# Combining the routed rows: sixteen buffers, a third row weighted by ScalarE and added by GpSimd, deviations in pairs

**Profiler page.** How to read it: one execution, slowest core, us unless ns; L and a number is a source line. 1 busy time by engine, 2 the same in 40 slices (tenths; PEclk the granted TensorE clock), 3 DMA queues, 4 the chain that set the end, 5 groups by cost and what they waited for, 6 DMA issues and landing times.

```text
span 526.7 us, 11867 instructions
## 1 busy us (share of the span) xinstructions
PE 430.2 (82%) x3676; PEld 406.4 (77%) x3676; DVE 347.3 (66%) x1087; ACT 279.7 (53%) x691; POOL 265.2 (50%) x383
## 2 busy tenths in 40 slices
PE   4788999998989999959769898989999999991000
PEld 4787899898989898849668898978999999980000
DVE  3835364747475565759465487789888888857671
ACT  1336362636364443523444587887778888871220
POOL 4103121263634343464545257868878888863441
PEclk9899999999999999986888799999999999996555
DMA  8702415161424323199991345322223333104550
GB/s 313 249 2 94 146 31 180 31 214 58 159 90 135 134 91 122 44 302 346 329 304 63 92 117 141 96 67 73 82 80 102 87 97 95 33 23 133 152 149 23
DMA packets 36954, 66.90 MB, mean 127 GB/s; under 512 B 5836, under 2 KB 24074, under 8 KB 36654
## 3 DMA queue, kind: packets, MB, share of 16 engines
q1 hardware_dynamic: 29502, 47.06, 29.8%
q0 software_dynamic: 5280, 11.12, 5.9%
q10 hardware_dynamic: 2112, 7.96, 3.8%
HBM read 45.42 MB, written 23.77 MB: 131 GB/s over the span
## 4 chain that ended last, share of the span: by engine, by line
PE 46%; issue 14%; POOL 11%; DVE 9%; DMA 9%; ACT 6%; SPq 2%; POOLq 0%; DVEq 0%; ACTq 0%
POOL routed L637 7%; PE p_qkv L1303 7%; PE p_o L1338 6%; DMA ycomb<-routed 6%; PE p_qkv L1311 5%; PE p_qkv L1464 5%; PE p_row L1267 5%; PE p_o L1331 5%; PE p_o L1486 4%; ACT kT L738 3%; POOL ve L627 2%; PE p_row L1420 2%; PE p_lg L1353 2%; PE p_scb L1320 2%; DVE acc L1142 2%
## 5 line engine op out<-in xcount | busy, mean ns | idle before, releaser
L637 POOL DMA_INDIRECT routed<-ysb,didx x62 | 77.6, 1251 | 15.3 <-issue 13.5
L1486 PE MATMUL p_o<-W,gT 128*128 (+1 forms) x420 | 80.8, 329 | 0.0
L1464 PE MATMUL p_qkv<-W,XH 128*128 (+1 forms) x234 | 75.6, 378 | 0.4 <-issue 0.3
L802 ACT ACTIVATE gT<-p_scb,lnc 128x128 f32<-128x128 f32 x186 | 71.3, 459 | 1.0 <-PE p_scb L1471 1.0
L1303 PE MATMUL p_qkv<-h0hi,wqkv 128*128 128x256 f32 x288 | 60.9, 292 | 9.6 <-issue 6.0
L1486 PEld LDWEIGHTS p_o<-W,gT 128*128 128x128 f32 x420 | 67.6, 192 | 0.0
L1303 PEld LDWEIGHTS p_qkv<-h0hi,wqkv 128*128 128x128 f32 x288 | 49.2, 195 | 11.1 <-issue 10.3
L786 ACT ACTIVATE g<-p_qkv 128x384 f32<-128x384 f32 x78 | 38.3, 491 | 35.1 <-PE p_qkv L1464 34.9
L622 POOL DMA_INDIRECT slots<-acc,idx x48 | 48.7, 1014 | 13.1 <-issue 11.9
L1464 PE MATMUL p_qkv<-W,XL 128*128 (+3 forms) x156 | 54.6, 350 | 0.0
L1303 PE MATMUL p_qkv<-h0lo,wqkv 128*128 128x256 f32 x192 | 51.9, 287 | 0.0
(11 more groups left out here) (171 smaller groups left out, 988.9 us busy)
## 6 DMA issues: line engine op xcount, KB each, us to landing
xg<-slots SPq DMA_DIRECT2D x62, 130.0 KB
kept<-W ACTq DMA_DIRECT2D x13, 576.0 KB, 6.1
W<-kept SPq DMA_DIRECT2D x13, 576.0 KB, 9.0
xin<-in_patches SPq DMA_DIRECT2D x16, 384.0 KB, 4.9
w1raw<-in_fc_w SPq DMA_DIRECT2D x16, 384.0 KB, 3.5
W<-in_fc_w SPq DMA_DIRECT2D x16, 288.0 KB, 9.2
ycomb<-routed SPq DMA_DIRECT2D x16, 288.0 KB, 3.1
slots<-in_spare SPq DMA_DIRECT2D x15, 130.0 KB, 2.5
```

Source lines behind the costliest of these rows:

```text
L637: pool.indirect_dma_start(Y, bass.IndirectOffsetOnAxis(ap=didx[i % NDI][:, 0:1], axis=0), ysb[i % NY][:, :], None, bounds_check=TRASH - 1, ...
L802: last = act.activation(gT[n % 2][:, cols], p_g[:, cols], ACT.Identity, bias=b, scale=w)
L1464: mm = pe.matmul(p_h[h_bank(n)], x, m, start=(k == 0), stop=(k == len(terms) - 1))
L1486: mm = pe.matmul(y, gT[n % 2][:, f * P:(f + 1) * P], c[:, f, :], start=(f == 0 and not last_shared), stop=(f == FC - 1))
```

**Starting point.**

- median of 3 runs: 527.87 us (526.68 to 528.11)
- profiled execution: 528.58 us, its span 526.7 us
- PE (TensorE matmul) busy: 430.2 us, 82% of the span
- VectorE (DVE): 347.3 us, 66%
- ScalarE (ACT): 279.7 us, 53%
- GpSimd (POOL): 265.2 us, 50%
- DMA `ycomb<-routed`: 16 issues of 288.0 KB, median 3.1 us to landing
- DMA `out<-acc`: 16 issues of 96.0 KB, median 1.6 us to landing

**Reference program.**

```python
topv, topi = jax.lax.top_k(probs, K_ROUTE)            # K_ROUTE = 3
combine = combine.at[arange(T)[:, None], topi].add(topv)
combine = combine.at[:, :K_SHARED].add(1.0)
...
y = jnp.einsum('eth,ehd->etd', h, fc2_w) + fc2_b[:, None, :]
out = jnp.einsum('te,etd->td', combine, y)
...
h = _layernorm(h + ffn(h))       # (x - m) / sqrt(v + 1e-5), over 192 elements
```

**Change tried.**

`ycomb` becomes one tensor with a place for each of the 16 token tiles, laid over the first-layer weights of experts 3 and up, which are no longer needed then. SyncE issues all 16 loads first and then waits for the tiles and stores them. Loads 0 and 1 have a semaphore each, later ones share one in pairs. The third weighted row is made by ScalarE (in place, scaled by the weight) and added to `acc` by GpSimd ahead of VectorE, which adds the other two. GpSimd computes deviations and shifts for two tiles at a time in four operations. ScalarE scales tile j and, in the same turn of its loop, normalises tile j-4.

```diff
 HEAD = 12
 SEQUENCE = [("s", j) for j in range(HEAD)] + [("r", i) for i in range(NR)] + [("s", j) for j in range(HEAD, NT)]
 NS = len(SEQUENCE)
-NX, NY, NC, NGB, NDI = 4, 3, 2, 3, 9
+NX, NY, NGB, NDI = 4, 3, 3, 9
 PREPS = [0] + list(range(3, E)) + [2, 1]
 KB = H + 2
 LOW, TAKEN = -1e30, -2e30
...
     return 0 if n < 8 else 1 if n < HEAD + 4 or n % 2 else 2
+def load_of(j):
+    return j if j < 2 else j // 2 + 1
 def y_before(n):
...
         past = [sb(f"past{b}", [P, 2]) for b in range(2)]
         didx = [sb(f"didx{b}", [P, 1], U32) for b in range(NDI)]
         taken = over(stage_at, stage_end)
-        ycomb = [taken(f"ycomb{b}", [P, ROUTE, D]) for b in range(NC)]
         crows = taken("crows", [P, 8, D])
         combT = taken("combT", [P, 2, P])
         st2 = taken("st2", [P, NT, 6])
         mv2 = taken("mv2", [P, NT, 2])
         ve2 = taken("ve2", [P, NT])
         rs2 = taken("rs2", [P, NT])
+        less2 = taken("less2", [P, NT])
         shift2 = taken("shift2", [P, NT])
+        after = over(w1_at + 3 * 4 * F * 4, w2_at)
+        ycomb = after("ycomb", [P, NT, ROUTE, D])
         XG = nc.dram_tensor("slots", [SLOTS, AW], F32).ap()
         Y = nc.dram_tensor("routed", [TRASH + P, D], F32).ap()
...
         s_combs = sem("s_combs")
         s_init = sem("s_init")
         s_initd = sem("s_initd")
-        s_yl = [sem(f"s_yl{b}") for b in range(NC)]
+        s_yl = [sem(f"s_yl{q}") for q in range(NT // 2 + 1)]
+        s_third = sem("s_third")
+        s_scaled = sem("s_scaled")
         s_f = sem("s_f")
         s_fp = sem("s_fp")
         s_fin = sem("s_fin")
...
             for b in range(NY):
                 sp.wait_ge(s_ysc[b], 16 * len(range(b, NR, NY)))
             for j in range(NT):
-                b = j % NC
-                need(sp, s_f, 5 * (j - NC) + 3 if j >= NC else 0)
-                sp.dma_start(ycomb[b][:, :, :], Y[0:TRASH, :].rearrange("(k t p) d -> t p k d", k=ROUTE, p=P)[j]) \
-                    .then_inc(s_yl[b], 16)
-                if j >= NC:
-                    sp.wait_ge(s_fin, j - NC + 1)
-                    sp.dma_start(out[(j - NC) * P:(j - NC + 1) * P, :], acc[:, j - NC, 0:D]).then_inc(s_out, 16)
-            for j in range(NT - NC, NT):
+                sp.dma_start(ycomb[:, j, :, :], Y[0:TRASH, :].rearrange("(k t p) d -> t p k d", k=ROUTE, p=P)[j]) \
+                    .then_inc(s_yl[load_of(j)], 16)
+            for j in range(NT):
                 sp.wait_ge(s_fin, j + 1)
                 sp.dma_start(out[j * P:(j + 1) * P, :], acc[:, j, 0:D]).then_inc(s_out, 16)
             sp.wait_ge(s_out, 16 * NT)
...
                 if 0 <= it + 1 < NS:
                     deviation(it + 1)
-            def final_deviation(j):
-                pool.wait_ge(s_f, 5 * (j + 1))
-                pool.tensor_scalar(ve2[:, j:j + 1], mv2[:, j, 1:2], EPS, None, ALU.add).then_inc(s_fp, 1)
-                pool.wait_ge(s_fp, 3 * j + 1)
-                pool.tensor_tensor(rs2[:, j:j + 1], ve2[:, j:j + 1], half[:, 0:1], ALU.pow).then_inc(s_fp, 1)
-                pool.wait_ge(s_fp, 3 * j + 2)
-                pool.tensor_scalar(shift2[:, j:j + 1], mv2[:, j, 0:1], rs2[:, j:j + 1], -1.0, ALU.mult, ALU.mult) \
-                    .then_inc(s_fp, 1)
+            def add_third(j):
+                pool.wait_ge(s_scaled, j + 1)
+                if j == 0:
+                    pool.wait_ge(s_initd, HEAD // 2)
+                    pool.wait_ge(s_ya, NT)
+                pool.tensor_tensor(acc[:, j, 0:D], ycomb[:, j, 2, :], acc[:, j, 0:D], ALU.add).then_inc(s_third, 1)
+            def final_deviation(m):
+                two = slice(2 * m, 2 * m + 2)
+                pool.wait_ge(s_f, 8 * (m + 1))
+                pool.tensor_scalar(less2[:, two], mv2[:, two, 0], -1.0, None, ALU.mult)
+                pool.tensor_scalar(ve2[:, two], mv2[:, two, 1], EPS, None, ALU.add).then_inc(s_fp, 1)
+                pool.wait_ge(s_fp, 3 * m + 1)
+                pool.tensor_tensor(rs2[:, two], ve2[:, two], half[:, 0:2], ALU.pow).then_inc(s_fp, 1)
+                pool.wait_ge(s_fp, 3 * m + 2)
+                pool.tensor_tensor(shift2[:, two], less2[:, two], rs2[:, two], ALU.mult).then_inc(s_fp, 1)
             pool.wait_ge(s_packl, 3)
             pool.wait_ge(s_bo, 16)
...
                     pool.tensor_tensor(crows[:, :, :], b2[:, :].unsqueeze(1).to_broadcast([P, 8, D]),
                                        rowmask.unsqueeze(2).to_broadcast([P, 8, D]), ALU.mult).then_inc(s_crow, 1)
             for j in range(NT):
-                final_deviation(j)
+                add_third(j)
+                if j % 2 and j > 2:
+                    final_deviation(j // 2 - 1)
+            final_deviation(NT // 2 - 1)
         @block.scalar
         def _(act):
...
                 if it == CONST_AT + 1:
                     act.wait_ge(s_combt, 1)
                     act.copy(combT[:, :, :], p_k[:, 0:2 * P].rearrange("p (c n) -> p c n", c=2)).then_inc(s_combs, 1)
-            for j in range(NT):
-                act.wait_ge(s_fp, 3 * (j + 1))
-                act.activation(acc[:, j, 0:D], acc[:, j, 0:D], ACT.Identity, bias=shift2[:, j:j + 1],
-                               scale=rs2[:, j:j + 1]).then_inc(s_fin, 1)
+            for j in range(NT + 4):
+                if j < NT:
+                    act.wait_ge(s_yl[load_of(j)], 16 if j < 2 else 32)
+                    act.activation(ycomb[:, j, 2, :], ycomb[:, j, 2, :], ACT.Identity, scale=wk[:, j, 2:3]) \
+                        .then_inc(s_scaled, 1)
+                if j >= 4:
+                    act.wait_ge(s_fp, 3 * ((j - 4) // 2 + 1))
+                    act.activation(acc[:, j - 4, 0:D], acc[:, j - 4, 0:D], ACT.Identity, bias=shift2[:, j - 4:j - 3],
+                                   scale=rs2[:, j - 4:j - 3]).then_inc(s_fin, 1)
         @block.vector
         def _(dve):
...
                                   acc[:, 2 * j:2 * j + 2, 0:D], ALU.add).then_inc(s_initd, 1)
             def combine(j):
-                b = j % NC
-                dve.wait_ge(s_yl[b], 16 * (j // NC + 1))
-                if j == 0:
-                    dve.wait_ge(s_initd, HEAD // 2)
-                    dve.wait_ge(s_ya, NT)
-                for k in range(ROUTE):
-                    dve.scalar_tensor_tensor(out=acc[:, j, 0:D], in0=ycomb[b][:, k, :], scalar=wk[:, j, k:k + 1],
+                dve.wait_ge(s_third, j + 1)
+                for k in range(ROUTE - 1):
+                    dve.scalar_tensor_tensor(out=acc[:, j, 0:D], in0=ycomb[:, j, k, :], scalar=wk[:, j, k:k + 1],
                                              in1=acc[:, j, 0:D], op0=ALU.mult, op1=ALU.add).then_inc(s_f, 1)
-                    dve.wait_ge(s_f, 5 * j + k + 1)
+                    dve.wait_ge(s_f, 4 * j + k + 1)
                 dve.bn_stats(st2[:, j, :], acc[:, j, 0:D]).then_inc(s_f, 1)
-                dve.wait_ge(s_f, 5 * j + 4)
+                dve.wait_ge(s_f, 4 * j + 3)
                 dve.bn_aggr(mv2[:, j, :], st2[:, j, :]).then_inc(s_f, 1)
             for b in range(2):
```

**Outcome.** New time over old: 0.9739, so faster.

The changed kernel took 513.66 us (median; 512.05 to 517.55), the kernel before 527.27 us beside it. The ratio is 0.9739, 95% interval 0.9704 to 0.9775: faster by about 13.6 us. The profiled execution took 515.09 us, its span was 513.2 us.

A forecast was written before the change was run, and what follows sets the result against it. Loads waiting for two buffers were taken to bound the last stage; first deviations near 481.4 us, six periods of 3.6 us and the tail end it at 506.0, 12 us before 517.96, so 527.87 becomes 516.0 us, range 511.5 to 519.5.

The forecast's parts named there:

- What bounded the stage: Last stage: loads of the routed rows bound it, 46.8% of the chain from 462 us, each waiting for one of two buffers.
- VectorE's share: Last stage, weighted additions: VectorE loses one of three, leaving about 1.4 us a tile, 2.8 us a pair.
- GpSimd's share: Last stage: two additions of about 0.6 us each and four small operations, about 1.7 us with gaps: 3.0 us a pair.
- ScalarE's order: Last stage: a pair's second scale stands behind a normalisation, adding some 0.6 us; 3.6 us a pair taken.
- six periods: Last stage: six pairs of tiles at 3.6 us each, bringing 503.0 us.
- The first deviations: Start of the last stage: they end near 481.4 us, as tiles 2 and 3 wait for a shared semaphore.
- The last pair of deviations: End of the last stage: GpSimd's final deviations, forecast to end at 504.7 us.
- the two normalisations: End of the last stage: ScalarE's final two normalisations, forecast to end at 506.0 us.
- The other side: Slower case, chance 0.02: GpSimd's operations half as long again, handovers adding 0.5 us each, over 5.5 us a pair, near 529 us.

**Why the prediction was right.**

**The main cause** is that the loads of the routed rows no longer wait, neither for one of two buffers nor, in SyncE's queue, behind the store of an earlier tile. With this part of the change alone the kernel took 517.1 us, and its last stage lasted 31.7 us instead of 42.6: 10.9 of the 13.4 us that the whole change takes out of the stage. The forecast was 516.0 us, range 511.5 to 519.5; measured were 513.66 us against 527.27 us, ratio 0.9739 (0.9704 to 0.9775).

**What bounded the stage.** The prediction said: the loads, by their 46.8% of the chain of waits, since each waits for one of two buffers. They were the bound, but the reason was half told. With sixteen buffers and the queue's order kept, the kernel took 527.2 us, ratio 0.9994 (0.9973 to 1.0014): a load stood behind a store that waited for its tile's normalisation, and three tiles took 7.3 to 7.7 us. The trace of the kernel before showed it: 9 of its 14 waiting loads were issued within 0.05 us of the end of a store's issue (the load at 488.04 us after the store at 487.64, 0.35 us long), and 5 when VectorE had freed the buffer. The sum did not suffer, because the change mends both; the reason given would not have told that both had to be mended. A reader who had taken the buffers alone for the cause would have given away the whole gain. What the queue's order is worth with two buffers was not tried; estimated from the trace of before, a loop held by the buffers alone takes 2.2 us a tile, against 2.5 before and 1.8 with nothing in the way.

**VectorE's share.** About 1.4 us a tile with one addition fewer: measured 1.37 us where GpSimd was not adding (480.16 to 481.53), 1.76 us where it was (489.26 to 491.02). The forecast had no such term. It cost little within a period, where GpSimd and ScalarE set the pace and VectorE had 0.12 us to spare in 3.26, but it shows at the start and at the end of the stage, as told below.

**GpSimd's share.** Forecast 3.0 us a pair; measured 2.8: two additions of 0.59 us and 1.53 us for the four small operations (487.11 to 488.64), and a short gap. The additions were guessed well by half of the 128x384 one and a fixed cost (0.6). The small ones came 0.2 us below the guess, as the shift took 0.20 us and the others 0.23.

**ScalarE's order.** The prediction added 0.6 us a pair, because the odd tile's scaling stands behind a normalisation. That wait is there in every period, as GpSimd's only idle time: 0.46 us. It was less because scaling takes 0.44 us, not the 0.55 of a normalisation, and starts 0.45 us after the start of the normalisation ahead of it (485.46 to 485.91), not 0.55. These two terms make the period 3.26 instead of 3.6 us, or 2.1 us over six periods.

**How the terms add up.** The last normalisation ended at 504.90 us, where 506.0 was forecast: 1.1 us early, as the balance of misses on both sides. The first deviations ended 0.75 us late (482.15 against 481.4): they waited for VectorE, whose first tiles met GpSimd's additions (two of its additions took 0.74 and 0.64 us, where 0.42 is usual), and not, as the prediction said, for tiles 2 and 3, which GpSimd had added by 480.08 us, while VectorE's second tile was done at 480.24. The six periods took 2.1 us less. The last pair of deviations came 2.2 us after the one before it (501.69 to 503.89) and not 1.7, again waiting for VectorE, and the two normalisations took 1.0 instead of 1.3 us. The rest of the 2.3 us between 516.0 and 513.66 does not lie in the stage: the profiled execution took 515.09 us, 1.4 us above the median. So the misses in part cancelled, and that the time came out closer than its parts is partly luck.

**What the order was worth.** ScalarE's order set the period, but hardly the time. With both scalings put first the wait was gone and the kernel took 513.8 us, not to be told from 513.66; the period fell to 3.02 us, where neither VectorE nor GpSimd has a gap. An idle time of 0.46 us in the chain was worth 0.24, since VectorE had so little to spare.

**The rest of the change** is worth 2.5 us of stage (31.68 to 29.17), and only as a whole. With the third row moved but one deviation a tile, the kernel took 522.6 us: GpSimd needed 2.25 us a tile and was never idle, and the stage lasted 37.8 us, 6 us more than with the third row left on VectorE. With the third row moved in two buffers and the old order of loads and stores, it took 540.6 us, ratio 1.0233 (1.0194 to 1.0271): VectorE was waiting for loads, so the work taken off it saved nothing, and the way round to the next load grew, since each tile's deviation, and behind it its store and the next load, now stood behind the following tile's addition on GpSimd. An order without that was not tried. The prediction priced the parts together and would not have told this. What the pairs would bring beside the loads ahead, without the third row, was not tried; VectorE had no gap there, so little is to be expected.

**The other side.** The prediction saw the kernel at 529 us if a pair took over 5.5 us. The longest period measured with the loads ahead was 4.5 us a pair (one deviation a tile), and that kernel was still 5 us faster than before (522.59 against 527.66 us).

**What to carry to other kernels.**

Ask of a waiting load not only whether its buffer is free but what stands ahead of it in its queue: a store that waits for the end of the pipeline closes the loop again, and here sixteen free buffers changed nothing (ratio 0.9994) until the loads went first. Take the waits away before the work: the same addition moved off VectorE was part of a gain where the loads were ahead, and the kernel lost 13 us with it where they were not. See what an engine that gets new work can lose: here GpSimd's third row (2 x 0.59 us a pair) paid only together with the paired deviations.

**What the hardware showed that was not expected.**

VectorE's weighted addition of 128x192, with both tensors in SBUF, took up to 0.78 us beside an addition of GpSimd, where it took at most 0.42 in the kernel before. In that kernel the same line reads (shortest, median and longest ns):

```profile
L1142 DVE SCALAR_TENSOR_TENSOR acc<-ycomb,wk,acc x48: 386/419/420, 475.9 to 515.0; 128x192 f32<-128x192 f32 x48
```

and in the kernel after:

```profile
L1159 DVE SCALAR_TENSOR_TENSOR acc<-ycomb,wk,acc x26: 384/419/780, 480.2 to 499.5; 128x192 f32<-128x192 f32 x26
```

The median is unchanged, so most of these instructions are not touched and only some meet the delay: the one at 499.47 us in the kernel after took 0.79 us in the chain, the one ahead of it (499.01) 0.43, and GpSimd's addition ran from 499.44 to 500.03. GpSimd is held too: its first small operation took 0.45 us in the median in the changed kernel with one deviation a tile, where it starts 0.05 us behind an addition of VectorE, and 0.22 in the kernel before.

The Trainium skill, SBUF — State Buffer, section "Who interferes with whom", says that a VectorE instruction with two SBUF inputs contends with a GpSimd instruction that reads SBUF, and that one side blocks until the other is done. The traces agree that each side can lose time to the other: 0.42 against 0.78 us on VectorE, 0.22 against 0.45 us on GpSimd. They do not tell how long one side stands still: VectorE's addition lost 0.36 us beside a GpSimd addition of 0.59 us.

With sixteen loads in the queue at once, a load took 6.2 us from issue to landing, in the median, instead of 3.1, yet all sixteen were issued within 11.4 us (472.00 to 483.43), 0.7 us apart: the time of one load grew, but after the first tiles the flow stayed ahead of the 1.6 us that a tile took to compute.
